# Reordering the softmax and the output path of a self-attention stage, and loading the values of cross-attention a tile earlier

**Profiler page.** One profiled execution on the slowest core, in us unless ns is written; L12 is line 12 of the kernel. 1 busy time (PEld: TensorE's weight loads), 2 busy tenths in 40 slices (PEclk: granted clock), 3 DMA queues, 4 the chain that ended last, 5 costly groups with the idle time before them and its releaser, 6 DMA issues. The chain is left out here.

```text
span 1716.2 us, 41748 instructions
## 1 busy us (share of the span) xinstructions
PE 1519.0 (89%) x14015; PEld 887.4 (52%) x14015; DVE 1157.8 (67%) x2465; ACT 861.9 (50%) x1733; POOL 842.6 (49%) x958
## 2 busy tenths in 40 slices
PE   6999999989899999984898989988896996799998
PEld 3565656566565656561344434433343564566655
DVE  6757475756747574735888878887876884566643
ACT  4434434352534344342777777776774531455531
POOL 1342424251423424247576767766753677244463
PEclk9999999999999999995999999999998999899999
DMA  6000000000000000002323332233210122433288
GB/s 227 1 1 1 1 0 0 0 0 0 0 0 0 0 0 0 1 19 75 97 75 104 94 103 83 87 106 92 74 55 13 58 82 90 118 117 121 77 138 173
DMA packets 57643, 97.98 MB, mean 57 GB/s; under 512 B 7904, under 2 KB 42720, under 8 KB 57536
## 3 DMA queue, kind: packets, MB, share of 16 engines
q1 hardware_dynamic: 41216, 69.10, 13.8%
q0 software_dynamic: 15312, 27.44, 6.3%
q10 hardware_dynamic: 1024, 0.26, 0.1%
HBM read 69.09 MB, written 27.56 MB: 56 GB/s over the span
## 5 line engine op out<-in xcount | busy, mean ns | idle before, releaser
L956 DVE TENSOR_REDUCE b_mx<-b_bank 128x2 f32<-128x512 f32 x512 | 339.7, 689 | 88.0 <-PE b_bank L1027 84.4
L926 ACT ACTIVATE b_pr<-b_bank 128x512 f32<-128x512 f32 x512 | 292.8, 596 | 128.0 <-PE b_bank L1042 123.2
L233 POOL TENSOR_TENSOR a_at<-a_a,a_at 128x512 f16<-128x512 f32 x128 | 146.1, 1162 | 238.0 <-ACT a_at L321 238.0
L1027 PE MATMUL b_bank<-b_kst,b_yst 32*128 32x256 f16 x1024 | 167.1, 279 | 73.6 <-DVE b_mx L956 28.2
L406 DVE TENSOR_TENSOR a_qcs<-a_bank,a_tabq 128x512 f32<-128x512 f32 x256 | 162.8, 683 | 91.9 <-PE a_bank L107 91.8
L1042 PE MATMUL b_bank<-b_yst,b_kst 32*128 32x256 f16 x1024 | 166.7, 277 | 0.0
L1056 PE MATMUL b_bank<-b_pr,b_vst 128*32 128x256 f32 x2048 | 166.4, 397 | 0.3 <-ACT b_num L912 0.3
L105 PE MATMUL a_bank<-a_wh,a_at 128*128 128x256 f16 x512 | 140.1, 274 | 8.3 <-POOL a_at L233 8.2
L107 PE MATMUL a_bank<-a_wh,a_at 128*128 128x256 f16 x512 | 139.6, 273 | 0.0
L106 PE MATMUL a_bank<-a_wl,a_at 128*128 128x256 f16 x512 | 139.6, 273 | 0.0
L1027 PEld LDWEIGHTS b_bank<-b_kst,b_yst 32*128 32x128 f16 x1024 | 53.6, 92 | 164.3 <-issue 64.7
(11 more groups left out here) (210 smaller groups left out, 3752.6 us busy)
## 6 DMA issues: line engine op xcount, KB each, us to landing
b_c<-in_ctxS SPq DMA_DIRECT2D x32, 512.0 KB, 6.6
b_y<-y_rows SPq DMA_DIRECT2D x128, 96.0 KB
c_z<-z_slots SPq DMA_DIRECT2D x71, 132.0 KB
x_res<-y_parts POOLq DMA_DIRECT2D x16, 512.0 KB, 6.4
b_wst<-in_wC SPq DMA_DIRECT2D x14, 512.0 KB, 7.2
a_at<-in_wA SPq DMA_DIRECT2D x10, 512.0 KB, 7.1
x_res<-in_x SPq DMA_DIRECT2D x8, 512.0 KB, 9.0
y_rows<-b_y SPq DMA_DIRECT2D x32, 128.0 KB
```

The costliest lines, as they stand in the source:

```text
L233: nc.gpsimd.tensor_tensor(head_cols(aTl, kv, p), pair_cols(a32[:, p % 2]), head_cols(aTh, kv, p), ALU.subtract).then_inc(a_lo, 1)
L926: nc.scalar.activation(pr[:, 4 * (t % 2) + ORDER[k], :], B[3 + TURN[t % 2][k]][:, :], ACT.Exp, scale=1.0 / (S_Y * S_C * float(np.sqrt(XD)) ...
L956: nc.vector.tensor_reduce(out=mx[:, t % 4, k::XJ].unsqueeze(2), in_=B[k % 2][:, :].rearrange("p (t l) -> p t l", t=2), axis=AX.X, op=ALU.m ...
L1027: ins = nc.tensor.matmul(B[k % 2][:, q * Q:(q + 1) * Q], yst[rows, r, h, q * P:(q + 1) * P], kst[rows, r, h * Q:(h + 1) * Q], start=True, ...
```

**Starting point.**

| what | us |
|---|---|
| median of 3 runs (lowest, highest) | 1726.46 (1722.46, 1733.49) |
| profiled execution: its own time | 1718.03 |
| profiled execution: span in the trace | 1716.2 |
| TensorE (PE) busy | 1519.0 (89%) |
| VectorE (DVE) busy | 1157.8 (67%) |
| ScalarE (ACT) busy | 861.9 (50%) |
| GpSimd (POOL) busy | 842.6 (49%) |

**Task.**

```python
def _L0_attn_ref(x, Wq, Wk, Wv, Wo):          # 16 heads, 4 key heads, head size 128
    q = (x @ Wq).reshape(B, L, H, HD)
    k = (x @ Wk).reshape(B, L, HKV, HD)
    v = (x @ Wv).reshape(B, L, HKV, HD)
    k = jnp.repeat(k, rep, axis=2); v = jnp.repeat(v, rep, axis=2)
    q = q * cos + jnp.roll(q, shift=1, axis=-1) * sin
    k = k * cos + jnp.roll(k, shift=1, axis=-1) * sin
    ...
    attn = jax.nn.softmax(jnp.einsum('bhqd,bhkd->bhqk', q, k) / math.sqrt(HD), axis=-1)
    out = jnp.einsum('bhqk,bhkd->bhqd', attn, v)
    return out.transpose(0, 2, 1, 3).reshape(B, L, H * HD) @ Wo

def _L0_xattn_ref(q, k, v, gamma):            # 8 heads over the features
    sm = jax.nn.softmax(jnp.einsum('bhdq,bhdl->bhql', qh, kh) * scale, axis=-1)
    return gamma * jnp.einsum('bhql,bhdl->bhdq', sm, vh).reshape(B, Dv, Lq)

x = x + _L0_attn_ref(_layernorm(x), ...)
x = x + _L0_xattn_ref(_layernorm(x), ctx_2048, ctx_2048, gamma)
x = x + _L0_ffn_ref(_layernorm(x), ...)       # a mixture of experts
```

**Patch.** In self-attention four things move. ScalarE's copy of an output tile out of PSUM (`out_copy`) is parted from the rounding of its high part (`out_hi`); the exponentials stand between the two, and the second half's copy stands behind the copies of the probabilities. The buffer `a32` has 4 slots instead of 2. GpSimd normalises a key head before it makes any low part of the head before. VectorE takes the last key head's row sums before the statistics of the next group, and its low part of the probabilities before the next group's normalisation. TensorE's projections are dealt out differently: tile 0's first eight heads in two pieces, tile 2's first eight heads ahead of the last transpositions, tile 3's first twelve heads ahead of the next group's transposition. In cross-attention the values have two buffers and are loaded one tile earlier.

```diff
--- before.py
+++ after.py
@@ -142,7 +142,7 @@
         st = sb("a_st", [P, 2, 512])
         pr = sb("a_pr", [P, 2, 512])
         pT = sb("a_pt", [P, 2, 2, 512], F16)
-        a32 = sb("a_a32", [P, 2, REP * P])
+        a32 = sb("a_a32", [P, 4, REP * P])
         sm = sb("a_sm", [P, 2, 3, 8])
         B = [ctx.enter_context(nc.psum_tensor(f"a_bank{n}", [P, 512], F32)) for n in range(8)]
 
@@ -230,20 +230,19 @@
                 def out_lo(kv, half):
                     for p in (2 * half, 2 * half + 1):
                         pool.wait_ge(a_hi, 16 * i + 4 * kv + p + 1)
-                        nc.gpsimd.tensor_tensor(head_cols(aTl, kv, p), pair_cols(a32[:, p % 2]), head_cols(aTh, kv, p), ALU.subtract).then_inc(a_lo, 1)
+                        nc.gpsimd.tensor_tensor(head_cols(aTl, kv, p), pair_cols(a32[:, p]), head_cols(aTh, kv, p), ALU.subtract).then_inc(a_lo, 1)
 
                 for j in range(GT):
                     rotate_k(j)
                 normalise(0)
-                for kv in range(1, HKV - 1):
+                for kv in range(1, HKV):
+                    normalise(kv)
                     out_lo(kv - 1, 0)
-                    normalise(kv)
-                    out_lo(kv - 1, 1)
-                out_lo(HKV - 2, 0)
+                    if kv < HKV - 1:
+                        out_lo(kv - 1, 1)
                 if not last:
                     used = (xhat_ok, GT * i + GT)
                     ln_rstd(nc, pool, mv, rstd, half[:, :], ln_mv, GT * i + 2 * GT, ln_add, i + 2, ln_rs, SETUP, waits=[used])
-                normalise(HKV - 1)
                 out_lo(HKV - 2, 1)
                 out_lo(HKV - 1, 0)
                 out_lo(HKV - 1, 1)
@@ -304,21 +303,23 @@
                         for c in chunks:
                             weight_hi(c)
 
+                def out_copy(kv, *tiles):
+                    for p in tiles:
+                        n = 16 * i + 4 * kv + p
+                        act.wait_ge(pv, n + 1)
+                        if kv >= 1:
+                            act.wait_ge(a_lo, n - 3)
+                        else:
+                            act.wait_ge(a_lo, 16 * i)
+                        nc.scalar.activation(a32[:, p], B[6 + p % 2][:, :], ACT.Copy, scale=1.0 / S_P).then_inc(a_cp, 1)
+
                 def out_hi(kv, *tiles):
                     if kv == 0 and 0 in tiles:
                         act.wait_ge(wo, 4 * i)
                         act.wait_ge(w_lo, NCH)
                     for p in tiles:
-                        n = 16 * i + 4 * kv + p
-                        act.wait_ge(pv, n + 1)
-                        if 4 * kv + p >= 2:
-                            act.wait_ge(a_lo, n - 1)
-                        else:
-                            act.wait_ge(a_lo, 16 * i)
-                        nc.scalar.activation(a32[:, p % 2], B[6 + p % 2][:, :], ACT.Copy, scale=1.0 / S_P).then_inc(a_cp, 1)
-                    for p in tiles:
                         act.wait_ge(a_cp, 16 * i + 4 * kv + p + 1)
-                        nc.scalar.activation(head_cols(aTh, kv, p), pair_cols(a32[:, p % 2]), ACT.Copy).then_inc(a_hi, 1)
+                        nc.scalar.activation(head_cols(aTh, kv, p), pair_cols(a32[:, p]), ACT.Copy).then_inc(a_hi, 1)
 
                 copy_v(0)
                 copy_kT(0)
@@ -335,13 +336,17 @@
                         exps(0, 0, 1)
                         copy_v(3)
                     else:
-                        out_hi(kv - 1, 0, 1)
+                        out_copy(kv - 1, 0, 1)
                         exps(kv, 0)
                         exps(kv, 1)
+                        out_hi(kv - 1, 0, 1)
+                    copy_pT(kv)
+                    if kv > 0:
+                        out_copy(kv - 1, 2, 3)
                         out_hi(kv - 1, 2, 3)
-                    copy_pT(kv)
-                out_hi(HKV - 1, 0, 1)
-                out_hi(HKV - 1, 2, 3)
+                for half in range(2):
+                    out_copy(HKV - 1, 2 * half, 2 * half + 1)
+                    out_hi(HKV - 1, 2 * half, 2 * half + 1)
                 if not last:
                     next_xT_hi(act, 2 * i + 2)
 
@@ -470,17 +475,16 @@
                         v_lo_part(3)
                 pT_lo(HKV - 2)
                 subtract_max(HKV - 1)
+                row_sums(HKV - 1)
                 if isinstance(i, int) and i == 0:
                     for g in range(1, GROUPS):
                         dve.wait_ge(x_in[g], 16)
                 if not last:
                     ln_statistics(nc, dve, tiles(i + 1), mv, stats, ln_st, ln_mv, i + 1, SETUP)
-                row_sums(HKV - 1)
+                pT_lo(HKV - 1)
                 if not last:
                     dve.wait_ge(xtr, 2 * i + 2)
                     normalise(i + 1)
-                pT_lo(HKV - 1)
-                if not last:
                     xT_lo_parts(2 * i + 2)
                 for j in range(GT):
                     dve.wait_ge(wo, 4 * i + j + 1)
@@ -643,6 +647,8 @@
                     scores(kv)
                     if kv < HKV - 1:
                         project_q(REP * (kv + 1) + 2)
+                    else:
+                        project_out(0, REP, done - REP)
                     transpose_scores(kv)
                     if kv == 0:
                         project_v(2)
@@ -658,24 +664,26 @@
                     if kv < HKV - 2:
                         project_q(REP * (kv + 2))
                     if kv == HKV - 2:
-                        project_out(0, 0, done - REP)
+                        project_out(0, 0, REP)
                     if kv == HKV - 1:
-                        project_out(0, done - REP, done)
+                        project_out(2, 0, done - REP)
                     transpose_probs(kv)
                     if kv < HKV - 2:
                         project_q(REP * (kv + 2) + 1)
+                project_out(0, done - REP, done)
                 project_out(1, done - REP, done)
                 values(HKV - 1, 0)
-                project_out(2, 0, done - REP)
+                project_out(3, 0, done - REP)
                 values(HKV - 1, 1)
                 project_out(2, done - REP, done)
+                project_out(3, done - REP, done)
                 if not last:
                     pe.wait_ge(a_cp, 16 * i + 16)
                     transpose_xhat(i + 1)
                 project_out(0, done, H)
                 project_out(1, done, H)
                 project_out(2, done, H)
-                project_out(3, 0, H)
+                project_out(3, done, H)
 
             in_loop(pe, body)
 
@@ -700,7 +708,7 @@
         hm = sb("hm", [P, 2, 2 * Q], F16)
         yst = sb("yst", [P, RING, XS, Q], F16)
         kst = sb("kst", [P, RING, XS * Q], F16)
-        vin = sb("vin", [P, 2, 2, 64])
+        vin = sb("vin", [P, 2, 2, 2, 64])
         vst = sb("vst", [P, 2, 2, 2, XH, 32])
         pr = sb("pr", [P, 8, 512])
         mx = sb("mx", [P, 4, 8])
@@ -719,7 +727,7 @@
 
         cst_in, zeroed, pool_init = sem("cst_in"), sem("zeroed"), sem("pool_init")
         ln_st, ln_mv, ln_add, ln_rs, y_ok = (sem(n) for n in ("ln_st", "ln_mv", "ln_add", "ln_rs", "y_ok"))
-        y_out, v_in = sem("y_out"), sem("v_in")
+        y_out, v_in = sem("y_out"), [sem(f"v_in{n}") for n in range(2)]
         y_in, c_in = [sem(f"y_in{n}") for n in range(2)], [sem(f"c_in{n}") for n in range(2)]
         hm_y, y_cv, hm_k, k_cv, v_cv = sem("hm_y"), sem("y_cv"), sem("hm_k"), sem("k_cv"), sem("v_cv")
         m_mm, m_red, m_tr, m_row = sem("m_mm"), sem("m_red"), sem("m_tr"), sem("m_row")
@@ -768,9 +776,10 @@
                     sp.wait_ge(k_cv, 2 * (p - 1))
                 sp.dma_start(c32[:, par, :, :], a["ctxS"][bass.ds(p, 1)].rearrange("o p s q -> (o p) s q")).then_inc(c_in[par], 16)
 
-            def load_values(p):
-                sp.wait_ge(v_cv, p)
-                sp.dma_start(vin[:, :, :, :], a["ctxT"][bass.ds(p, 1)].rearrange("o p (t b c) -> (o p) t b c", t=2, b=2)).then_inc(v_in, 16)
+            def load_values(p, par):
+                if not (isinstance(p, int) and p < 2):
+                    wait_apart(sp, SETUP, (v_cv, p - 1))
+                sp.dma_start(vin[:, par, :, :, :], a["ctxT"][bass.ds(p, 1)].rearrange("o p (t b c) -> (o p) t b c", t=2, b=2)).then_inc(v_in[par], 16)
 
             def store_y(p, par, earlier):
 
@@ -779,9 +788,8 @@
                 sp.dma_start(y_dram[par].rearrange("r s q -> s r q"), y[:, par, :]).then_inc(y_out, 16)
 
             def stack_y(p, par):
-                sp.wait_ge(y_out, 16 * (p + 1))
-                if not (isinstance(p, int) and p < 2):
-                    sp.wait_ge(y_cv, 2 * (p - 1))
+                used = [(y_cv, 2 * (p - 1))] if not (isinstance(p, int) and p < 2) else []
+                wait_apart(sp, SETUP, (y_out, 16 * (p + 1)), *used)
                 rows = y_dram[par].rearrange("(j d) s q -> j d (s q)", j=XJ)
                 for j in range(XJ):
```

(17 more changed lines are left out.)

**Predicted.** The prediction took TensorE to bound self-attention: waits of 10.4, 8.8 and 8 us go, 27 us, less 4 us given back at the third head, with 0 us from cross-attention; forecast 1703 us, range 1692 to 1718.

**Outcome.** New time over old: 0.970, so faster.

| | before | after |
|---|---|---|
| median of 4 runs, us | 1729.53 | 1670.16 |
| lowest to highest, us | 1722.46 to 1733.49 | 1668.18 to 1681.50 |
| traced execution, us | 1718.03 | 1668.53 |
| self-attention in the trace, us | 767.6 | 732.0 |
| cross-attention in the trace, us | 529.5 | 517.3 |

The ratio is 0.970 with a 95% interval of 0.966 to 0.974: 3% faster. The stages are cut at the first row of layer-norm statistics of the next stage. The traced execution of before took 11.5 us less than the median, so the two traces show 49.5 us of the 59 us between the medians.

What follows compares the result with a forecast made beforehand.

Steps and rivals of the forecast that it cites:

- The early load of the values: Cross-attention: loading a tile earlier frees GpSimd, which waits 67.6 us for values, but not the path; 0 us.
- The largest wait: Self-attention: most of the 20.8 us of TensorE's waits were taken as the first key head's and expected to stay.
- the 0.5 that was taken: Self-attention, third key head: its transpositions lose filler as a 1.3 us projection piece moves; 0.5 us a group, 4 us, given back.
- The prediction's terms, 1.3, 1.1 and 1.0 less 0.5: Self-attention, per group: last head's transposition waits, its values-product wait and two low-part waits go; third head gives back 0.5 us.
- the last head's waits of 1.30 and 1.11 us: Self-attention: TensorE's waits before two transpositions and the values product go, 10.4 and 8.8 us over 8 groups.
- the waits for low parts: Self-attention: about two in a group at 0.5 us go, because the projection needing them runs later; 8 us.
- The strongest way to the other side: Self-attention: waits reappear at third head and group's end, 2.5 us a group more than won; 1746 us; slower by over 1%: 0.05.

**Why the prediction was right in direction and wrong in size.**

The forecast was 1703 us, 23 us less than before, all of it from waits of TensorE in self-attention. The measured time is 1670 us. The main cause is of the forecast kind: TensorE waits less in self-attention. A group at full clock is 4.04 us shorter (93.13 to 89.09), and the stage went from 767.6 to 732.0 us, of which about 29 are shorter groups and about 6.5 the clock. GpSimd's order, a head's normalisation ahead of the previous head's low parts, is needed for it (put back alone, the kernel took 1749.7 us, 80 more than the whole change), but so are the orders of the other lists that were put back alone. Three terms were mis-sized, and the largest miss is the first.

**The early load of the values, taken as 0 us, is worth 12 to 15 us.** The prediction read in the list of waits that TensorE waited for GpSimd's stacks only 5 times, 24.3 us, 20.6 of them at the start, and concluded that GpSimd was off the path. That step failed. With the load alone put back the kernel took 1684.7 us against 1670.2, and a tile at full clock 15.32 us against 14.93, 12.5 us over 32 tiles. The waits were there under another name: the first matmul of a stack waits for the stack and for VectorE, and the list puts such a wait down to one of them, mostly to VectorE. What gives it away is the distance from GpSimd's end to TensorE's start: 0.34 to 0.37 us in 13 of 22 tiles before, with 13.6 us of idle time ahead of them, and over 2 us in all 22 after, with none (8 of the 13.6 us were won, the rest came back at other matmuls). GpSimd waited 67.6 us for values in the same stretch, its stacks came late, and those were on the path.

**The largest wait was given to the wrong head.** The prediction held that most of the 20.8 us of waits for the normalisation were the first key head's and would stay. By the order of TensorE's list the long one, 1.48 us, is the second head's: shortly before it stands the values product of the first head. The first head's share is 0.34 us in a group and did stay. The second head's fell from 1.82 to 1.12 us (0.7 us in a group). The scores' copies are a gain the prediction did not count: with a piece of projection behind the scores, 0.4 us in a group went there. Against this the third head gave back 1.03 us in a group (0.08 to 1.11), not the 0.5 that was taken. The terms named here make 3.5 us in a group; the rest of the measured 4.04 is spread over small differences that no row here shows. The prediction's terms, 1.3, 1.1 and 1.0 less 0.5, made 2.9, or 23 us in all where the stage gave about 29 at full clock.

**The clock was left out.** Waits can cost more than their length. In four of the eight groups of before, TensorE's granted clock fell from 2.4 to 1.2 GHz for 3.4 us right after the second head's waits, at about 1.6 us each. With that wait filled by 12 matmuls that nobody reads, the four stretches went, and the kernel before took 1715.4 us instead of 1722.1. The Trainium skill (TensorE: Matmul & The Clock Gate, What's actually happening) says that the clock follows how busy the array has been recently; this run agrees. After the change the second and the third head's waits are 1.1 us each, and in the traced execution no stretch at half clock lies in self-attention.

By these terms the change brings 29 + 15 + 6.5, about 50 us. The two traces differ by 49.5; the median of before was 1729.5 us in the four executions beside the change and 1723.9 and 1722.1 in two sets of 14, so between 52 and 59 us were measured. No row accounts for what is left.

What was right: the last head's waits of 1.30 and 1.11 us and the waits for low parts went, as the prediction summed them. The strongest way to the other side, waits that reappear at the third head and the group's end, did happen at the third head, but with 1.03 us against 5 won. The change is lost, in part or in whole, when one list is left as it was: with TensorE's projections dealt out as before the kernel took 1753.8 us, since pieces ahead of the third and the last head's transpositions then wait 4.0 and 3.5 us for low parts made after a normalisation; with VectorE's two moves undone it took 1708.2 us. Of the lists that were put back alone, GpSimd's, TensorE's and VectorE's, each is needed; ScalarE's was put back only together with GpSimd's (1726.8 us), so its own share stays open.

**What to carry to other kernels.**

When an instruction waits for several semaphores, don't conclude from the list of waits that an engine is off the path: measure from the end of that engine's work to the start of its reader, and if it is the same short time in many rounds, the reader probably waits for it; removing the wait settles it. Where the granted clock falls behind a short wait of TensorE, count that loss too (here about 1.6 us behind 1.8 us of waits, in four groups of eight), and look whether other work can be put into the wait. When the lists of several engines are reordered, order all of them for the same critical chain: here VectorE's, GpSimd's or TensorE's list alone, put back, cost 38, 80 and 84 us.

**What the runs showed of the hardware.**

A normalisation of 128 x 256 float32 values on VectorE took 0.41 us alone and 1.06 to 1.25 us beside work of GpSimd. Four of them, VectorE's row of before and of after:

```profile
373.14 4.50 DVE L100 TENSOR_SCALAR a_xhat<-x_res,a_mv,a_rstd 128x256 f32 x4 [0.96 <-POOL a_rstd L96]
```

```profile
450.50 2.21 DVE L100 TENSOR_SCALAR a_xhat<-x_res,a_mv,a_rstd 128x256 f32 x4
```

GpSimd's rows of before in that time, a normalisation and two low parts back to back:

```profile
373.07 2.10 POOL L227 TENSOR_TENSOR a_pr<-a_pr,a_sm 128x512 f32<-128x512 f32 x2
375.13 2.36 POOL L233 TENSOR_TENSOR a_at<-a_a,a_at 128x512 f16<-128x512 f32 x2
```

After, GpSimd was idle during the first two, it began a low part towards the end of the third (0.41 us), and only the last, which ran beside that low part from start to end, took 1.25 us. The Trainium skill (GPSIMD Engine Reference, Specifications) lists GpSimd's SBUF interfaces as shared with VectorE, with contention for some forms of VectorE's instructions; the rows agree in that this instruction slows down beside GpSimd's. So VectorE's low part of the probabilities, which stood behind these four before, probably came late in part because of GpSimd's work beside them. No run separates this from the place in the list.
